# Tuned kernel on eight cores: x laid out for 8 KB rows, its loads alternating with the scan weights, and new engine orders up to the fold

**Profiler page.** The page is one execution under the profiler, slowest core; times in us unless marked ns, Lnnn a source line. Parts: engine busy times, 40 slices in busy tenths (PEclk is TensorE's granted clock), DMA queues, the critical chain, the costliest instruction groups (busy, mean ns, idle before and its releaser), DMA issues.

```text
span 256.7 us, 3632 instructions; the slowest of 8 cores (252.2 to 256.7 us)
## 1 busy us (share of the span) xinstructions
PE 218.3 (85%) x1056; PEld 100.6 (39%) x1056; DVE 200.2 (78%) x331; ACT 173.5 (68%) x250; POOL 34.3 (13%) x61
## 2 busy tenths in 40 slices
PE   0033979599999399999999999999999999999883
PEld 0022334234444144454444444444444444443331
DVE  0489707799987899978999998898999889872143
ACT  0264289925569999999956688769568673456821
POOL 2532000200010000000000042134432110011100
PEclk9999999869999979999999999999999999999999
DMA  5999999999864209907938049222985845334364
GB/s 75 254 186 215 158 175 169 172 313 250 250 122 70 59 0 305 183 6 251 177 66 314 15 169 241 43 43 42 331 243 152 217 124 164 151 138 82 121 209 163
DMA packets 30634, 41.19 MB, mean 160 GB/s; under 512 B 22419, under 2 KB 22419, under 8 KB 30230
## 3 DMA queue, kind: packets, MB, share of 16 engines
q1 hardware_dynamic: 26144, 24.13, 33.2%
q0 software_dynamic: 4176, 16.78, 30.5%
q10 hardware_dynamic: 294, 0.05, 0.1%
HBM read 35.70 MB, written 8.39 MB: 172 GB/s over the span
## 4 chain that ended last, share of the span: by engine, by line
PE 68%; DMA 14%; ACT 9%; issue 5%; POOL 2%; DVE 1%; ACTq 0%; DVEq 0%; SPq 0%; POOLq 0%
PE ps L413 20%; PE ps L476 18%; PE ps L441 11%; DMA ws<-w_scan 10%; PE ps L456 9%; PE ps L427 7%; DMA xs<-x 3%; PE ps L471 2%; ACT xn L597 1%; PE ps L399 1%; DMA xnT<-w 1%; ACT xn L595 1%; ACT w L659 1%; DVE xlast L1061 1%; POOL xs L332 1%
## 5 line engine op out<-in xcount | busy, mean ns | idle before, releaser
L413 PE MATMUL ps<-xnT,ws 128*128 128x512 bf16 x256 | 63.1, 405 | 7.7 <-DMA ws<-w_scan 4.5
L476 PE MATMUL ps<-w,xnT 128*128 128x512 bf16 x256 | 57.9, 379 | 2.2 <-DMA xnT<-w 2.2
L413 PEld LDWEIGHTS ps<-xnT,ws 128*128 128x128 bf16 x256 | 26.0, 103 | 41.4 <-issue 16.1
L476 PEld LDWEIGHTS ps<-w,xnT 128*128 128x128 bf16 x256 | 24.9, 98 | 32.9 <-issue 3.2
L399 PE MATMUL ps<-ident_sb,xn 128*128 128x128 bf16 x128 | 11.1, 240 | 23.8 <-ACT xn L585 21.8
L427 PE MATMUL ps<-w,w 128*128 128x512 bf16 x128 | 30.3, 394 | 0.3 <-ACT w L643 0.3
L456 PE MATMUL ps<-wpb,hT 128*128 128x512 bf16 x128 | 29.9, 379 | 0.0
L441 PE MATMUL ps<-w,w 128*128 128x512 bf16 x128 | 28.8, 379 | 0.0
L617 ACT ACTIVATE ab<-ps 128x1024 f32<-128x1024 f32 x16 | 16.4, 1022 | 16.4 <-PE ps L413 16.4
L689 ACT ACTIVATE bt<-ps 128x1024 f32<-128x1024 f32 x15 | 15.1, 1011 | 10.9 <-PE ps L476 10.9
L351 POOL TENSOR_SCALAR ve<-ss 128x1 f32<-128x1 f32 x16 | 7.0, 435 | 113.0 <-ACT xn L659 69.6
(11 more groups left out here) (88 smaller groups left out, 307.7 us busy)
## 6 DMA issues: line engine op xcount, KB each, us to landing
w<-w_ffn POOLq DMA_DIRECT2D x8, 512.0 KB, 9.5
xs<-x POOLq DMA_DIRECT2D x2, 2048.0 KB, 30.3
xs<-x SPq DMA_DIRECT2D x2, 2048.0 KB, 9.8
y<-xs SPq DMA_DIRECT2D x8, 512.0 KB, 3.2
xs<-x SPq DMA_DIRECT2D x4, 512.0 KB, 10.2
xs<-x POOLq DMA_DIRECT2D x4, 512.0 KB, 11.0
ws<-w_scan POOLq DMA_DIRECT2D x4, 512.0 KB, 21.7
w<-w_ffn1t POOLq DMA_DIRECT2D x2, 1024.0 KB, 34.1
```

The lines of the kernel that those rows point to most:

```text
L413: mm = e.matmul(pair("m", q, h, ep)[:, 512 * e2:512 * (e2 + 1)], ws[:, job, e2, g, :], xnT[:, q % 2, g, :], start=(g == 0), stop=(g == 7))
L476: mm = e.matmul(pair("f", q, jt)[:, 512 * c:512 * (c + 1)], xnT[:, q % 2, g, 128 * jt:128 * (jt + 1)], w123[:, g, 512 * c:512 * (c + 1)], ...
```

**Old kernel.**

- time, median of 3 runs: 258.17 us (257.53 to 258.8)
- the profiled execution's own time: 258.25 us
- span of the slowest core (3): 256.7 us
- spans of all cores: 252.2 to 256.7 us
- granted TensorE clock by core, share of full speed: 0.973 to 0.987
- PE (TensorE) busy: 218.3 us, 85%
- DVE (VectorE) busy: 200.2 us, 78%
- ACT (ScalarE) busy: 173.5 us, 68%
- POOL (GpSimd) busy: 34.3 us, 13%

**Reference program.**

```python
B, T, D, k = 8, 2048, 1024, 256
def attn(x):                                  # called on layernorm(x)
    xn = rms_norm(x)
    M = (xn @ W_m.T).reshape(B, T, k, 2, 2)
    M = M / max(sqrt(sum(M**2, (-2, -1))), 1e-6)
    S = prefix_products_along_T(M)            # 2x2 matrices
    h = (S @ v).reshape(B, T, 2 * k)
    return layernorm_input + out_scale * (h @ W_proj.T)
def ffn(x):                                   # called on layernorm(x)
    return tanh(x @ W1 @ W2 @ W3 + bias)
x = x + attn(layernorm(x))
x = x + ffn(layernorm(x))
```

**Patch.** Tokens: tile jt of a chunk now takes half jj = jt // 2 and parity jt % 2 (before: the other way round), so that a partition's two rows lie side by side, 8 KB, in DRAM and in SBUF; `column` puts the transposed tiles where they were. The second chunk of x comes in two halves of 1 MB in place of four pieces, alternating with the weights: ws0, ws1, half, ws2, half, ws3. The fourth chunk's load now stands behind all four pieces of `w2` in the queue on GpSimd. Splitting the bias into three bf16 rows moves behind the first chunk's statistics. The first chunk's shift -mean * rstd is computed on ScalarE; tiles 0, 1 and 3 of the second chunk are normalised on VectorE. TensorE, ScalarE and VectorE get new orders up to the fold: the transposes of tiles 2 and 3 of chunk 1 before the last scan job of chunk 0, and ScalarE's statistics of chunk 3 (`stats_act`) later.

```diff
@@ -36,8 +36,8 @@
         ("t", 0, 0), ("t", 0, 1), ("m", 0, 0, 0), ("m", 0, 0, 1), ("t", 1, 0), ("m", 0, 1, 0),
-        ("m", 0, 1, 1), ("t", 1, 1), ("m", 1, 0, 0), ("m", 1, 0, 1), ("f1", 0), ("m", 1, 1, 0),
-        ("f1", 1), ("m", 1, 1, 1), ("f1", 2), ("f1", 3), ("t", 2, 0), ("f1", 4), ("f1", 5),
+        ("t", 1, 1), ("m", 0, 1, 1), ("m", 1, 0, 0), ("m", 1, 0, 1), ("m", 1, 1, 0), ("f1", 0),
+        ("m", 1, 1, 1), ("f1", 1), ("f1", 2), ("f1", 3), ("t", 2, 0), ("f1", 4), ("f1", 5),
         ("t", 2, 1), ("f1", 6), ("f1", 7), ("m", 2, 0, 0), ("t", 3, 0), ("m", 2, 0, 1),
@@ -79,8 +79,8 @@
-    x_v = x_d.rearrange("(q jj p par) d -> q p par jj d", q=4, jj=2, p=128, par=2)
-    y_v = y_d.rearrange("(q jj p par) d -> q p par jj d", q=4, jj=2, p=128, par=2)
+    x_v = x_d.rearrange("(q jj p par) d -> q p jj (par d)", q=4, jj=2, p=128, par=2)
+    y_v = y_d.rearrange("(q jj p par) d -> q p jj (par d)", q=4, jj=2, p=128, par=2)
...
@@ -152,7 +153,8 @@
         turned = sem("tile_turned")
-        x_in = [[sem(f"x_in{q}_{jt}") for jt in range(4)] for q in range(2)]
+        x_in = [[sem(f"x_in0_{jt}") for jt in range(4)]]
+        x_in += [[half for half in (sem("x_in1_0"), sem("x_in1_1")) for _ in range(2)]]
         x_in += [[sem(f"x_in{q}")] * 4 for q in (2, 3)]
...
@@ -201,6 +203,18 @@
+        def rows(d_v, q, jt):
+
+            return d_v[q, :, jt // 2, D * (jt % 2):D * (jt % 2 + 1)]
+
+        def piece(t):
+
+            return t.rearrange("p (jj par) d -> p jj (par d)", jj=2)
+
+        def column(jt):
+
+            return 128 * (2 * (jt % 2) + jt // 2)
+
         def xn2(n):
@@ -217,21 +231,21 @@
                 e.dma_start(out=xs[:, SLOT1[q], jt, :],
-                            in_=x_v[q, :, jt // 2, jt % 2, :]).then_inc(x_in[q][jt], 16)
+                            in_=rows(x_v, q, jt)).then_inc(x_in[q][jt], 16)
             def load_second(q):
                 if q == 0:
-                    e.wait_ge(xn_ready, 12)
+                    e.wait_ge(xn_ready, 8)
                 elif q == 1:
                     e.wait_ge(wp_turned, 128)
                 else:
                     wait_full(e, "m", 3, 1, 1)
-                e.dma_start(out=(xs[:, SLOT2[q]] if q < 2 else xthird).rearrange(
-                    "p (par jj) d -> p par jj d", par=2), in_=x_v[q]).then_inc(x2_in[q], 16)
+                e.dma_start(out=piece(xs[:, SLOT2[q]] if q < 2 else xthird),
+                            in_=x_v[q]).then_inc(x2_in[q], 16)
             def load_wp():
-                e.wait_ge(xn_ready, 8)
+                e.wait_ge(xn_ready, 4)
                 e.dma_start(out=scalec[:, :], in_=sc_d).then_inc(scale_in, 16)
...
@@ -326,25 +340,20 @@
-            def load_first(q, *jt):
+            def load_first(q, *jj):
                 if q == 1:
-                    e.dma_start(out=xs[:, SLOT1[q], jt[0], :],
-                                in_=x_v[q, :, jt[0] // 2, jt[0] % 2, :]).then_inc(x_in[q][jt[0]], 16)
+                    e.dma_start(out=piece(xs[:, SLOT1[q]])[:, jj[0], :],
+                                in_=x_v[q, :, jj[0], :]).then_inc(x_in[q][2 * jj[0]], 16)
                     return
-                if q == 2:
-                    for k in range(4):
-                        e.wait_ge(xn0_ready[k], 1)
-                else:
-                    e.wait_ge(xn_ready, 4)
-                e.dma_start(out=xs[:, SLOT1[q]].rearrange("p (par jj) d -> p par jj d", par=2),
-                            in_=x_v[q]).then_inc(x_in[q][0], 16)
+                for k in range(4):
+                    e.wait_ge(xn01_ready[q - 2][k], 1)
+                e.dma_start(out=piece(xs[:, SLOT1[q]]), in_=x_v[q]).then_inc(x_in[q][0], 16)
             def load_last():
                 e.wait_ge(scan_done, 3)
-                e.dma_start(out=xlast.rearrange("p (par jj) d -> p par jj d", par=2),
-                            in_=x_v[3]).then_inc(x2_in[3], 16)
+                e.dma_start(out=piece(xlast), in_=x_v[3]).then_inc(x2_in[3], 16)
@@ -356,21 +365,20 @@
             e.wait_ge(x_in[0][0], 16)
-            for jt in (0, 1, 2):
-                load_first(1, jt)
             load_ws(0)
-            load_first(1, 3)
-            for i in (1, 3, 2):
-                load_ws(i)
+            load_ws(1)
+            load_first(1, 0)
+            load_ws(2)
+            load_first(1, 1)
+            load_ws(3)
             load_w1(0)
             load_w1(1)
             load_w2(0)
             load_first(2)
-            load_w2(1)
+            for i in (1, 2, 3):
+                load_w2(i)
             load_first(3)
-            load_w2(3)
             load_w3(0)
-            load_w2(2)
             for i in (1, 2, 3):
...
@@ -454,8 +462,8 @@
                         mm = e.matmul(pair("p", q, jt)[:, 512 * c:512 * (c + 1)],
-                                      hT[:, q % 2, kt, jt // 2,
-                                         128 * (jt % 2):128 * (jt % 2 + 1)],
+                                      hT[:, q % 2, kt, jt % 2,
+                                         128 * (jt // 2):128 * (jt // 2 + 1)],
                                       wpb[:, kt, 512 * c:512 * (c + 1)],
@@ -489,15 +497,15 @@
             scan_in(0, 1, 0)
-            scan_in(0, 1, 1)
             turn(1, 2)
             turn(1, 3)
+            scan_in(0, 1, 1)
             scan_in(1, 0, 0)
             scan_in(1, 0, 1)
+            scan_in(1, 1, 0)
             fold1(0)
-            scan_in(1, 1, 0)
+            scan_in(1, 1, 1)
             fold1(1)
-            scan_in(1, 1, 1)
             fold1(2)
@@ -577,6 +585,12 @@
+            def shift0(jt):
+
+                e.wait_ge(lnr_ready, jt + 1)
+                e.activation(bxn[:, jt:jt + 1], negm[:, jt:jt + 1], AF.Copy,
+                             scale=lnr[:, 1, jt:jt + 1]).then_inc(ln_ready, 1)
+
             def apply1(q, jt):
...
@@ -603,7 +617,7 @@
                 out = e.activation(
-                    xnT[:, q % 2, :, 128 * jt:128 * (jt + 1)],
+                    xnT[:, q % 2, :, column(jt):column(jt) + 128],
                     src[:, 1024 * (jt % 2):1024 * (jt % 2 + 1)].rearrange(
@@ -704,60 +718,58 @@
-            e.activation(lnr[:, 0, 0:1], one[:, :], AF.Ln)
-            rstd(0, 0, 1)
-            rstd(0, 1, 2)
-            apply1(0, 0)
-            rstd(0, 2, 3)
-            apply1(0, 1)
+            e.activation(sx[:, 0:1], one[:, :], AF.Ln)
+            for jt in (0, 1):
+                rstd(0, jt, jt + 1)
+                shift0(jt)
+                apply1(0, jt)
             turned_out(0, 0)
-            rstd(0, 3, 4)
+            for jt in (2, 3):
+                rstd(0, jt, jt + 1)
+                shift0(jt)
             for jt in (1, 2, 3):
                 turned_out(0, jt)
+            m_out(0, 0, 0)
             rstd(1, 0, 2)
-            apply1(1, 0)
-            m_out(0, 0, 0)
-            apply1(1, 1)
             m_out(0, 0, 1)
             turned_out(1, 0)
+            turned_out(1, 1)
             rstd(1, 2, 4)
-            turned_out(1, 1)
+            apply1(1, 2)
             inverse(0, 0)
-            apply1(1, 2)
             m_out(0, 1, 0)
-            apply1(1, 3)
-            m_out(0, 1, 1)
             turned_out(1, 2)
             turned_out(1, 3)
+            m_out(0, 1, 1)
+            m_out(1, 0, 0)
             inverse(0, 1)
-            m_out(1, 0, 0)
             m_out(1, 0, 1)
+            m_out(1, 1, 0)
+            inverse(1, 0)
             fold1_out(0)
-            inverse(1, 0)
-            m_out(1, 1, 0)
+            rstd(2, 0, 4)
+            apply1(2, 0)
+            m_out(1, 1, 1)
             fold1_out(1)
-            rstd(2, 0, 4)
-            m_out(1, 1, 1)
-            stats_act(3, 0)
             inverse(1, 1)
-            apply1(2, 0)
-            stats_act(3, 1)
-            turned_out(2, 0)
-            stats_act(3, 2)
             apply1(2, 1)
             fold1_out(2)
             apply1(2, 2)
+            turned_out(2, 0)
             fold1_out(3)
+            apply1(2, 3)
             turned_out(2, 1)
-            apply1(2, 3)
+            stats_act(3, 0)
             fold1_out(4)
-            stats_act(3, 3)
-            cast(0)
             turned_out(2, 2)
+            stats_act(3, 1)
             fold1_out(5)
             turned_out(2, 3)
+            stats_act(3, 2)
+            fold1_out(6)
+            cast(0)
+            stats_act(3, 3)
             rstd(3, 0, 4)
-            fold1_out(6)
             fold1_out(7)
...
@@ -873,9 +883,13 @@
                 sl = slice(4 * q + lo, 4 * q + hi)
+                if q == 0:
+                    e.tensor_scalar(negm[:, sl], mv[:, sl, 0], -1.0, None, OP.mult)
                 e.tensor_scalar(lnin[:, 0, sl], mv[:, sl, 1], EPS_LN, None, OP.add)
                 e.tensor_scalar(lnin[:, 1, sl], mv[:, sl, 1], 1.0 + EPS_RMS,
                                 EPS_LN * EPS_RMS, OP.mult, OP.add).then_inc(var_ready, 1)
+
+            batches = [4]
@@ -892,10 +906,13 @@
-            def apply1(jt):
```

(54 more changed lines are left out.)

**Outcome.** The edit cost 1.4% of the run time.

The kernel after takes 261.96 us (median of 8 runs, 261.22 to 262.40) against 258.22 us: a ratio of 1.0143, 95% interval 1.0125 to 1.0161, so it is 3.7 us slower. The slowest core's span went from 256.7 to 260.5 us.

A forecast was written before the change was run, and what follows sets the result against it. The prediction took TensorE, without a gap from about 90 us, as the bound. About 7 us plus some 6 us would be saved ahead of it, 7 of the 13 reaching the end: 258.2 less 7 is 251, range 246.5 to 256.5.

The forecast's parts named there:

- The last weight block lands near 38.6 us as before: Before the second chunk: no bytes move away, so the last scan-weight block lands near 38.6 us as before.
- the second chunk's scan jobs start 7 us earlier: TensorE, second chunk: with one scan job and no transposes behind the last weights, start near 43 instead of 49.8 us.
- The late statistics save 6 us more: TensorE near 80 to 90 us: chunk 4's statistics after the first fold outputs save some 6 us more idle.
- TensorE runs without a gap from 90 us: TensorE from about 90 us: a full stretch, so the time is that stretch plus what TensorE loses ahead of it.
- the 7 us that were counted as gain: At the kernel's end: of 13 us saved ahead on TensorE, 7 us were counted as reaching the end.
- VectorE gives back only part: VectorE: its scan of chunk 0 starts only 4 us earlier; it takes three normalisations of 0.81 us from ScalarE.
- The way to a slower time: VectorE's first scan no earlier, or chunk four late with statistics holding ScalarE: idle moves behind 90 us, 260 us; slower 0.06.

**Why the prediction was wrong.**

The main cause of the 3.7 us: the change puts ScalarE's statistics of the fourth chunk of x behind the fold outputs, so that the normalisation which opens that chunk comes later and TensorE runs dry for 8.34 us, then works partly at the half clock. Moving those statistics late in the old kernel, with no other part of the change but the order of its neighbours, gave 262.59 us, ratio 1.0146 against the whole change's 1.0143. Moving them forward in the new kernel gave 258.21 us, ratio 0.9989.

- *The last weight block lands near 38.6 us as before; with one scan job and no transposes behind it, the second chunk's scan jobs start 7 us earlier, near 43 us.* The start is right, 43.03 against 49.80 us, but by luck: the path to it was another. The last weight block, issued at 12.2 us and landed 20.5 us later, was there at about 32.7 us. The last scan job of the first chunk began at 39.02 us all the same, because the two transposes ahead of it in TensorE's order waited 1.71 us for a normalisation on ScalarE. Why the block landed earlier, no run separates. At fold job 2 the lead is even 9.7 us, because two jobs that took 9.95 us before now run at the full clock.

- *The late statistics save 6 us more of TensorE's idle near 80 to 90 us.* This is the step that failed. The statistics were counted as removed from TensorE's path, while they only moved on it: the fourth chunk's first transpose needs them as well, and they now stand at the end of a stretch in which ScalarE is full. It worked nearly without a gap from 73.7 to 104.0 us before and from 72.2 to 106.2 after. Four pieces of about 3 us, counted as 2.5 (85.73 to 88.73 for the first), at the end of that stretch, then the rsqrt, the shift and the normalisation one after the other, put that normalisation at 106.15 instead of 104.00 us. TensorE's waits between fold job 2 and the third scan job of chunk 2 rose from 4.9 to 15.8 us: instead of 6 us saved, 10.9 more, which is more than the lead of 9.7. The fourth chunk's first transpose starts 1.3 us later than before (107.54 against 106.27), and it and the job behind it, below the full clock, add 2.4 us (6.3 us to the second transpose instead of 3.9). That is the 3.7 us.

- *TensorE runs without a gap from 90 us, so an earlier arrival there is an earlier end.* True of the old trace, wrong as a limit, and so the 7 us that were counted as gain failed too. TensorE's lack of gaps hid that ScalarE was nearly as full: it was busy 29.13 of 30 us from 90 to 120 us, and the prediction quoted VectorE's share of that window but not ScalarE's. With the statistics moved forward in the new kernel the lead bought nothing either, 258.21 us: five waits on ScalarE made 12.1 us, 7.3 more than before.

- *VectorE gives back only part; its scan starts about 4 us earlier.* Right in kind, too large: the scan of chunk 0 starts at 35.30 instead of 38.41 us, 3.1 earlier, and less of it is left further on. VectorE, whose work is in program order, reaches the third chunk's statistics at 63.36 us against 65.43, 2.1 us earlier, although that chunk had landed at 54.3 us (issued 19.3, 35.0 to landing). ScalarE waits for them, and two finished PSUM pairs stand behind that wait in its order. Emptying those two pairs first took 3.3 us off the new kernel (ratio 1.0014), and with the statistics forward too it ran in 255.42 us, ratio 0.9873. That an earlier place of the third chunk's statistics on VectorE would give more of the lead back is only argued; it wasn't run.

- *The way to a slower time: VectorE's scan comes no earlier, or the fourth chunk lands late; TensorE's idle moves behind 90 us, 260 us.* The idle did move there, but for neither reason: the scan came earlier, and the chunk landed at 69.4 us (issued 38.6, 30.8 to landing), against 69.5 before. The order of the work alone did it, and the range, which ended at 256.5, left this case out.

ScalarE takes a finished PSUM pair only when its turn in the program comes: in the new kernel the last scan job of chunk 1 ended at about 60.5 us and was read at 73.31, while ScalarE waited 3.97 and 2.48 us for other work. The Trainium skill's page Perfetto Trace Analysis, section Tensor Engine Instruction (MATMUL, LD_WEIGHTS), says that ScalarE's and VectorE's execution queues are strictly first in, first out. The trace agrees: from 62.94 to 106.15 us ScalarE's rows stand in the order of its program.

Behind the 8.34 us gap the granted clock is 0.50 (107.5 to 110 us) and then 0.68 (110 to 114), and one job of 16 matmuls takes 5.69 us against 3.62 at the full clock. The Trainium skill's page TensorE: Matmul & The Clock Gate, section "Wait — 56ns, not 53.3ns?", has 512-column matmuls start 426.7 ns apart at 1.2 GHz and 215.7 ns at 2.4 GHz. The full-clock job agrees: 3.62 us less the last matmul's 0.38, over 15, is 216 ns; the slow job, by the same sum 354 ns, lies between the two levels.

**What to carry to other kernels.**

When a change moves work on a second engine from in front of one wait to behind it, follow that work to its own last reader: a wait that vanishes at one place comes back at the reader, and as one long gap it can cost the clock as well (here 8.34 us, with the next job 2.1 us slower). An engine that runs without a gap hides how full its feeder is; read the busy share of every engine in the same window before calling one of them the limit. On an engine that takes its work in order, put what is already finished (here two PSUM pairs) ahead of what still waits for another engine.

**What was not expected of the hardware.**

The price of an idle TensorE depends on how its waits fall. One wait of 8.34 us cost 5.69 - 3.62 = 2.1 us more in the job behind it, 2.2 us (5.80 - 3.62) behind a gap of 8.06 us in the old kernel with the statistics late, and 2.5 us (6.15 - 3.62) behind one of 8.33 us in the new kernel with two PSUM pairs emptied first. Yet in the new kernel with the statistics forward, two waits of 2.41 and 1.43 us close together were followed by the slowest of these jobs, 6.34 us, at a granted clock of 0.50 (92.8 to 95 us) and 0.58 (95 to 99). So breaking a gap into short waits does not by itself save the clock.

With rows of 8 KB and the new pieces the number of packets under 8 KB fell from 30230 to 26614, while the third and fourth chunk's loads took 35.0 and 30.8 us from issue to landing, against 37.6 and 23.0 before; what the rows alone are worth was not measured.
